# Mixture routing with both choices in one tensor, padded rows marked by a constant, and the combination table formed later

## The diff under test

The one-hot rows of both choices are written by one comparison into one tensor `hots`. The number to compare with is now a constant over tiles and experts, `expert_no`, made on GpSimd at the start, with -1 in the padded rows, so that these match no expert and need no multiplication by `valid`. The slots of both choices come from one product and one sum, and two additions write them as integers and as floats. The combination table is formed behind the slot matrices (in the second mixture behind the experts' order too), and TensorE turns it, and ScalarE copies it, behind the last expert. The 14 products on zeros behind the counts become 17.

```diff
@@ -175,8 +175,8 @@
         top_f = sb("top_f", [P, NT, 8])
         pair = sb("pair", [P, NT, 4])
         comb = sb("comb", [P, NT, E1])
-        first_hot = sb("first_hot", [P, NT, E1])
-        chosen = sb("chosen", [P, NT, E1])
+        hots = sb("hots", [P, 2, NT, E1])
+        expert_no = sb("expert_no", [P, NT, E1])
         both = sb("both", [P, NT, E1])
         before = sb("before", [P, NT, E1])
         tokens_n = sb("tokens_n", [P, E1])
@@ -192,9 +192,11 @@
         scan_b = sb("scan_b", [P, 2, E1])
         chunk_i = sb("chunk_i", [P, E1], I32)
         slot = sb("slot", [P, NT, E1])
+        by_choice = sb("by_choice", [P, 2, NT, E1])
         slot_f = sb("slot_f", [P, 2, NT])
         slot_i = sb("slot_i", [P, 2, NT], I32)
-        pad_slot = sb("pad_slot", [P, 2])
+        slot_sum = sb("slot_sum", [P, 2, NT])
+        pad_slot = sb("pad_slot", [P, 2, NT])
         below = sb("below", [P, P])
         moe_b2 = sb("moe_b2", [E1, 2, D])
         moe_b1 = sb("moe_b1", [P, 2, 64])
@@ -479,9 +481,13 @@
             pool.iota(iota_f[:], pattern=[[1, E1]], base=0, channel_multiplier=0, allow_small_or_imprecise_dtypes=True)
             link(pool.iota(chunk_from[:], pattern=[[0, E1], [P, NT]], base=0, channel_multiplier=0, allow_small_or_imprecise_dtypes=True))
             link(pool.memset(chunk_from[:, 0:RING, 0:1], -1.0))
-            link(pool.iota(pad_slot[:], pattern=[[P, 2]], base=CHUNKS * P, channel_multiplier=1, allow_small_or_imprecise_dtypes=True))
-            pool.affine_select(out=pad_slot[:], in_=pad_slot[:], compare_op=ALU.is_ge, fill=0.0, base=-LAST,
+            pool.memset(pad_slot[:, :, 0:NT - 1], 0.0)
+            link(pool.iota(pad_slot[:, :, NT - 1], pattern=[[P, 2]], base=CHUNKS * P, channel_multiplier=1, allow_small_or_imprecise_dtypes=True))
+            pool.affine_select(out=pad_slot[:, :, NT - 1], in_=pad_slot[:, :, NT - 1], compare_op=ALU.is_ge, fill=0.0, base=-LAST,
                                pattern=[[0, 2]], channel_multiplier=1)
+            link(pool.iota(expert_no[:], pattern=[[0, NT], [1, E1]], base=0, channel_multiplier=0, allow_small_or_imprecise_dtypes=True))
+            pool.affine_select(out=expert_no[:, NT - 1, :], in_=expert_no[:, NT - 1, :], compare_op=ALU.is_ge, fill=-1.0, base=LAST - 1,
+                               pattern=[[0, E1]], channel_multiplier=-1)
             pool.iota(group_f[0:1, 1, :], pattern=[[1, EGN]], base=1, channel_multiplier=0, allow_small_or_imprecise_dtypes=True)
             pool.iota(group_f[0:1, 0, :], pattern=[[-1, EGN]], base=EGN, channel_multiplier=0, allow_small_or_imprecise_dtypes=True)
             link(pool.memset(below[:], 1.0))
@@ -739,8 +745,6 @@
                 normT_half(nth, normed_T[:, 1, :])
                 act.wait_ge(S["gdiff_ready"], m + 1)
                 act.activation(pair[:, :, 1], pair[:, :, 0], ACT.Exp).then_inc(S["gexp_ready"], 1)
-                act.wait_ge(S["combT_filled"], m + 1)
-                act.activation(comb_T[0:experts, :], bank(3)[0:experts, :], ACT.Copy).then_inc(S["combT_kept"], 1)
                 act.wait_ge(S["small_loaded"], 16 * 5)
                 act.wait_ge(S["slots_ready"], m + 1)
                 Q = width // P // 4
@@ -817,6 +821,8 @@
                             run_next(None, ranked(k * RING + (RING + u + 1)))
                     for u in range(RING):
                         run_next(None, ranked(quads * RING + (RING + u + 1)) if u + 1 < RING else None)
+                act.wait_ge(S["combT_filled"], m + 1)
+                act.activation(comb_T[0:experts, :], bank(3)[0:experts, :], ACT.Copy).then_inc(S["combT_kept"], 1)
 
             halves_no = act.alloc_register("act_half")
             turned_no = act.alloc_register("act_turned")
@@ -1163,26 +1169,17 @@
                     ins = dve.max_index(top_i[:, i, :], top[:, i, :], gates[:, i, 0:experts])
                 link(ins)
                 dve.tensor_tensor(pair[:, :, 0], top[:, :, 1], top[:, :, 0], ALU.subtract).then_inc(S["gdiff_ready"], 1)
-                link(dve.tensor_copy(top_f[:], top_i[:]))
-                ch, fh, bo = (a[:, :, 0:experts] for a in (chosen, first_hot, both))
-                wide = lambda column: column[:, :, None].broadcast_to([P, NT, experts])
-                expert_no = iota_f[:, None, 0:experts].broadcast_to([P, NT, experts])
-                dve.tensor_tensor(fh, expert_no, wide(top_f[:, :, 0]), ALU.is_equal)
-                link(dve.tensor_tensor(ch, expert_no, wide(top_f[:, :, 1]), ALU.is_equal))
-                link(dve.tensor_tensor(bo, ch, fh, ALU.add))
-                valid = v_tok[:, NT - 1, 0, P:P + 1]
-                link(dve.tensor_scalar(both[:, NT - 1, 0:experts], both[:, NT - 1, 0:experts], valid, None, ALU.mult))
-                dve.sem_inc(S["chosen_ready"], 1)
+                link(dve.tensor_copy(top_f[:, :, 0:2], top_i[:, :, 0:2]))
+                each = [P, 2, NT, experts]
+                ho, by, sl = hots[:, :, :, 0:experts], by_choice[:, :, :, 0:experts], slot[:, :, 0:experts]
+                link(dve.tensor_tensor(ho, expert_no[:, None, :, 0:experts].broadcast_to(each),
+                                       top_f[:, :, 0:2].rearrange("p t v -> p v t")[:, :, :, None].broadcast_to(each), ALU.is_equal))
+                dve.tensor_tensor(both[:, :, 0:experts], ho[:, 0], ho[:, 1], ALU.add).then_inc(S["chosen_ready"], 1)
 
                 dve.wait_ge(S["gexp_ready"], m + 1)
                 link(dve.tensor_scalar(pair[:, :, 0], pair[:, :, 1], 1.0, None, ALU.add))
                 link(dve.reciprocal(pair[:, :, 2], pair[:, :, 0]))
-                link(dve.tensor_tensor(pair[:, :, 3], pair[:, :, 1], pair[:, :, 2], ALU.mult))
-                cb, sl = comb[:, :, 0:experts], slot[:, :, 0:experts]
-                dve.tensor_tensor(cb, fh, wide(pair[:, :, 2]), ALU.mult)
-                link(dve.tensor_tensor(sl, ch, wide(pair[:, :, 3]), ALU.mult))
-                link(dve.tensor_tensor(cb, cb, sl, ALU.add))
-                dve.sem_inc(S["comb_ready"], 1)
+                dve.tensor_tensor(pair[:, :, 3], pair[:, :, 1], pair[:, :, 2], ALU.mult)
 
                 dve.wait_ge(S["ranks_filled"], m + 1)
                 within = gps[:, 0:NT * experts].rearrange("p (t e) -> p t e", t=NT)
@@ -1213,14 +1210,10 @@
                     link(dve.tensor_tensor(b[:, 0:rows_, d:experts], a[:, 0:rows_, d:experts], a[:, 0:rows_, 0:experts - d], ALU.add))
                     a, b, d = b, a, 2 * d
                 link(dve.tensor_tensor(sl, sl, a[:, 0, None, 0:experts].broadcast_to([P, NT, experts]), ALU.add))
-                dve.tensor_tensor(fh, fh, sl, ALU.mult)
-                link(dve.tensor_tensor(ch, ch, sl, ALU.mult))
-                dve.tensor_reduce(slot_f[:, 0, :], fh, AX.X, ALU.add)
-                link(dve.tensor_reduce(slot_f[:, 1, :], ch, AX.X, ALU.add))
-                link(dve.scalar_tensor_tensor(out=slot_f[:, :, NT - 1], in0=slot_f[:, :, NT - 1], scalar=valid, in1=pad_slot[:],
-                                              op0=ALU.mult, op1=ALU.add))
-                link(dve.tensor_copy(slot_i[:], slot_f[:]))
-                dve.sem_inc(S["slots_ready"], 1)
+                link(dve.tensor_tensor(by, ho, sl[:, None, :, :].broadcast_to(each), ALU.mult))
+                link(dve.tensor_reduce(slot_sum[:], by, AX.X, ALU.add))
+                dve.tensor_tensor(slot_i[:], slot_sum[:], pad_slot[:], ALU.add).then_inc(S["slots_ready"], 1)
+                link(dve.tensor_tensor(slot_f[:], slot_sum[:], pad_slot[:], ALU.add))
 
                 hot_n = [0]
 
@@ -1261,6 +1254,8 @@
                     link(dve.tensor_reduce(rank_f[:], taken, AX.X, ALU.add))
                     dve.tensor_scalar(rank_i[:, 0, :], rank_f[:, 0, :], 1.0, None, ALU.max)
                     dve.tensor_copy(rank_i[:, 1, :], rank_f[:, 1, :]).then_inc(S["order_ready"], 1)
+                link(dve.tensor_tensor(by, ho, pair[:, :, 2:4].rearrange("p t v -> p v t")[:, :, :, None].broadcast_to(each), ALU.mult))
+                dve.tensor_tensor(comb[:, :, 0:experts], by[:, 0], by[:, 1], ALU.add).then_inc(S["comb_ready"], 1)
                 Q = width // P // 4
 
                 def keep_turned(turn):
@@ -1812,11 +1807,7 @@
                 pe.matmul(gps[:, 512:512 + NT * experts], ones[:], both[:, :, 0:experts], start=True, stop=True)\
                     .then_inc(S["ranks_filled"], 1)
 
-                pe.wait_ge(S["comb_ready"], m + 1)
-                for i in range(NT):
-                    ins = pe.transpose(mps[0:experts, 3 * 512 + i * P:3 * 512 + (i + 1) * P], comb[:, i, 0:experts], ident[:])
-                ins.then_inc(S["combT_filled"], 1)
-                keep_warm(14, 0)
+                keep_warm(17, 0)
                 hot_n = m * 2 * NT
                 for i in range(NT):
                     pe.wait_ge(S["hot_made"], hot_n + i + 1)
@@ -1824,7 +1815,6 @@
```

(6 more changed lines are left out.)

## The program it belongs to

```python
gate_scores = jnp.einsum('bsd,ed->bse', x, Wg) + bg
topk_scores, topk_idx = jax.lax.top_k(gate_scores, K)            # K = 2
topk_probs = jax.nn.softmax(topk_scores, axis=-1)
combine = jnp.sum(topk_probs[..., None] * jax.nn.one_hot(topk_idx, E), axis=-2)
for e in range(E):
    h = jax.nn.relu(jnp.einsum('bsd,hd->bsh', x, W1[e]) + b1[e])
    y = jnp.einsum('bsh,dh->bsd', h, W2[e]) + b2[e]
    out = out + combine[..., e:e + 1] * y
```

## Where the time went without the edit

| | before |
|---|---|
| median of 3 runs | 872.54 us (869.76 to 874.73) |
| the profiled execution | 874.47 us, span 872.5 us |
| TensorE (PE) busy | 735.5 us, 84% |
| VectorE (DVE) busy | 480.6 us, 55% |
| ScalarE (ACT) busy | 271.3 us, 31% |
| GpSimd (POOL) busy | 142.2 us, 16% |
| mean granted TensorE clock | 0.939 of full |
| routing of the first mixture, gates to last slot matrix (L1157 to L1237) | 453.70 to 466.4 us |
| routing of the second mixture | 757.28 to 772.1 us |

### Its profile

The page is one execution under the profiler, slowest core; times in us unless marked ns, Lnnn a source line. Parts: engine busy times, 40 slices in busy tenths (PEclk is TensorE's granted clock), DMA queues, the critical chain, the costliest instruction groups (busy, mean ns, idle before and its releaser), DMA issues. The chain is left out here.

```text
span 872.5 us, 13315 instructions
## 1 busy us (share of the span) xinstructions
PE 735.5 (84%) x3885; PEld 534.5 (61%) x3886; DVE 480.6 (55%) x1302; ACT 271.3 (31%) x564; POOL 142.2 (16%) x180
## 2 busy tenths in 40 slices
PE   4777888899799979998999989959788747899991
PEld 3333336587658766875677989945654523468890
DVE  4788896065426452645045222236986997763336
ACT  1556562432343243422211222201105553012220
POOL 4100002020301020112316100035010100260005
PEclk9999999999999999999999999987889967899995
DMA  9910001000200021002022464433000200029613
GB/s 346 368 49 0 0 0 49 1 1 1 106 40 1 1 85 60 1 1 113 32 97 84 156 238 172 154 128 114 1 0 1 96 1 1 0 70 362 223 36 89
DMA packets 29426, 71.47 MB, mean 82 GB/s; under 512 B 2745, under 2 KB 20802, under 8 KB 25410
## 3 DMA queue, kind: packets, MB, share of 16 engines
q1 hardware_dynamic: 27458, 65.62, 20.7%
q0 software_dynamic: 1920, 5.25, 1.9%
HBM read 56.32 MB, written 14.53 MB: 81 GB/s over the span
## 5 line engine op out<-in xcount | busy, mean ns | idle before, releaser
L1555 PEld LDWEIGHTS mps<-q_T,ff_w 128*128 128x128 f32 x736 | 88.3, 195 | 7.9 <-issue 6.5
L1555 PE MATMUL mps<-q_T,ff_w 128*128 128x128 f32 x736 | 89.4, 279 | 4.3 <-DMA ff_w<-in_moe_w 2.6
L1873 PE MATMUL gps<-ff_w,att_T 128*128 128x256 f32 x368 | 85.5, 381 | 2.1 <-ACT att_T L782 1.7
L1555 PE MATMUL mps<-normed_T,ff_w 128*128 128x512 f32 (+1 forms) x288 | 82.3, 441 | 2.7 <-DVE normed_T L921 2.7
L463 POOL TENSOR_SCALAR var_eps<-mv 128x2 f32<-128x2 f32 (+1 forms) x36 | 10.0, 277 | 447.3 <-DVE mv L895 401.6
L1555 PE MATMUL mps<-ff_w,arena 128*128 128x256 f32 x360 | 79.0, 380 | 4.3 <-ACT arena L615 4.3
L1635 PE MATMUL gps<-graph 128*128 128x512 bf16 x352 | 65.7, 317 | 13.2 <-DVE graph L991 6.9
L1555 PEld LDWEIGHTS mps<-ff_w,arena 128*128 128x128 f32 x360 | 68.0, 190 | 14.4 <-ACT arena L615 5.4
L1873 PEld LDWEIGHTS gps<-ff_w,att_T 128*128 128x128 f32 x368 | 67.4, 190 | 11.6 <-ACT att_T L782 2.4
L1555 PEld LDWEIGHTS mps<-normed_T,ff_w 128*128 128x128 f32 x288 | 44.8, 193 | 39.9 <-issue 36.3
L1282 DVE TENSOR_SCALAR att_T<-mps,moe_b 128x128 f32<-128x128 f32 x92 | 29.7, 348 | 61.5 <-PE mps L1555 61.5
(11 more groups left out here) (359 smaller groups left out, 1218.2 us busy)
## 6 DMA issues: line engine op xcount, KB each, us to landing
ff_w<-in_moe_w SPq DMA_DIRECT2D x16, 1024.0 KB, 6.9
ff_w<-in_moe_w SPq DMA_DIRECT2D x24, 512.0 KB, 5.4
ff_w<-in_ff_w SPq DMA_DIRECT2D x8, 1024.0 KB, 11.2
mix_w<-in_mix_w SPq DMA_DIRECT2D x4, 1024.0 KB, 4.8
expert_out<-arena SPq DMA_DIRECT2D x32, 128.0 KB, 1.9
expert_in<-arena SPq DMA_DIRECT2D x1, 3456.0 KB, 25.4
expert_out<-arena SPq DMA_DIRECT2D x1, 3456.0 KB, 30.5
graph<-expert_in SPq DMA_DIRECT2D x1, 1792.0 KB, 11.5
```

Of the source, the lines that this page charges most:

```text
L1555: ins = pe.matmul(out[:, c:c + w], lhsT, rhs[:, c:c + w], start=(n == 0), stop=(n == len(pairs) - 1))
L1873: ins = pe.matmul(gps[:, 512:512 + D], hid_chunk[:, j, :], wd[:, j, :], start=(j == 0), stop=(j == J - 1))
```

## Expected

The prediction took VectorE's one-after-another operations in the mixtures' routing as the bound where the change acts: 872.5 - 3.1 + 0.9 + 0.5 = 870.8 us, a gain of 0.2%, range 867.5 to 874.0 us.

## On the chip

Change in run time: -0.47%.

| | before | after |
|---|---|---|
| median of 20 runs each | 873.67 us (869.76 to 877.04) | 869.49 us (868.08 to 871.82) |
| ratio, 95% interval | | 0.9953 (0.9941 to 0.9965): 3.1 to 5.2 us less |
| the profiled execution | 874.47 us, span 872.5 us | 870.78 us, span 869.0 us |
| gates' bias addition to first slot matrix, first mixture | 7.92 us | 6.37 us |
| the same, second mixture | 9.18 us | 7.53 us |

The forecast was 870.8 us, 0.2% less; measured were 0.47% less.

A forecast was written before the change was run, and what follows sets the result against it.

The forecast's parts named there:

- 3.1 us from the routings: Routing of the two mixtures: VectorE's chain of operations gets 1.5 to 1.6 us shorter a mixture, 3.1 in all.
- 0.76 us a mixture for the table moved away: First mixture's routing: VectorE takes the finished counts 0.76 us late, behind the combination table; moving the table gives that back.
- 0.35 for the single comparison: Ahead of the counting: one comparison and no multiplication of padded rows remove about two operations, 0.35 us.
- 0.45 for the slots' end: From L1216 to the first slot matrix: product, sum and two additions need about 0.8 us instead of 1.25, saving 0.45.
- 0.9 us lost at the start: Kernel start: the new constant's iota, affine select and memset on GpSimd delay VectorE's first work by 0.9 us.
- 0.4 us lost because 17 fillers: Second mixture: 17 fillers on TensorE, begun earlier than the 14 before, may overrun the earlier slots by 0.4 us.
- 0 to 0.3 us at the mixtures' ends: Five transposes and a copy, about 1.5 us, before the bias products; mostly hidden by VectorE's 3.03 us gather wait.
- the size of the losses: Whole kernel: 0.9 us at the start plus 0.5 us more were set against the 3.1 us gain.

## Afterwards

### Why the prediction held, and by how much it was small

The main cause of the measured gain (873.67 to 869.49 us, 4.2 us) is the shorter chain of small VectorE operations between the gates and the first slot matrix: it took 7.92 and 9.18 us in the two mixtures and takes 6.37 and 7.53 us, 3.2 us less. With all of the change kept and idle copies put into VectorE's chain ahead of the counting and ahead of the slot product, so that the chains took 7.89 and 8.96 us, the kernel was back at the time of before (ratio 1.0002, 0.9984 to 1.0019), where the whole change has 0.9953 (0.9941 to 0.9965). The gap between the two intervals is 1.7 us, between the middle values 4.3 us: at least 1.7 us are shown to hang on the chain, and the rows have 3.2 us for it.

- Forecast: 3.1 us from the routings, of which 0.76 us a mixture for the table moved away, 0.35 for the single comparison and 0.45 for the slots' end. Measured 3.2 us: the sum was right, and so was each place. In the first mixture VectorE reached the counts 0.06 us after they were done instead of 0.76 (0.70 us), the stretch from the first comparison to the counting went from 0.92 to 0.53 us (0.39), and that from the slot product to the first slot matrix from 1.25 to 0.83 us (0.42). But the parts don't add up when each is made alone. With the table late alone the routings were 1.54 us shorter, with the one tensor and the constants alone 2.71 us, with both 3.2 us. VectorE has to wait for TensorE's counts anyway, and once the table takes two operations and not three it is nearly hidden in that wait, so moving it adds only 0.2 to 0.3 us a mixture to the rest of the change. In the total that can't be seen: the one tensor and the constants alone had 0.9946 (0.9928 to 0.9964), as much as everything together.
- Forecast: 0.9 us lost at the start, since a new constant stands ahead of VectorE's first work. The place was right, the size was not: 0.52 us (7.04 to 7.56 us). The iota (the instruction that writes the numbers) was priced by another of the same 128x80 that takes 0.46 us, and took 0.23 us; memset and affine select (which puts -1 in the padded rows) overlapped with their neighbours, starting 0.06 and 0.16 us ahead of the next instruction. With the constant made behind the start signal VectorE began at 7.04 us again; that the kernel's end moved with it could not be seen in nine runs (0.9960, 0.9938 to 0.9983).
- Forecast: 0.4 us lost because 17 fillers (TensorE's products on zeros behind the counts) might overrun the slots in the second mixture. Measured nothing: at the full clock they took 3.83 us and ended 1.41 us ahead of the slot products. The 4.43 us of 14 fillers before came from a half clock that this profile didn't have (granted clock 0.50 from 762.7 to 765.0 us before, and 14 fillers took 3.19 us at the full clock). With 14 fillers after the change the kernel was no slower (0.9932, 0.9907 to 0.9957), so they were not needed either.
- Forecast: 0 to 0.3 us at the mixtures' ends for the transposes and the copy. Measured 0.00 and 0.09 us; VectorE still waits 1.72 us there for the gather.

So 870.8 us was forecast and 869.49 measured, inside the range, on the right side of before. That the times lie only 1.3 us apart is in part luck: the forecast started from 872.5 us, where 20 runs of the kernel before have a median of 873.67, and the gain was forecast as 1.7 us and measured as 4.2. The step that missed is the size of the losses: 1.4 us were put against the gain, and the rows show 0.5 to 0.6. That makes 2.7 us of gain by the rows, 0.9969. The measured 0.9953 is 1.4 us more, and 0.9969 lies just outside its interval.

What the 1.4 us are stays open. They are not the three fillers: without them the ratio was 0.9932 (0.9907 to 0.9957), no slower. The one tensor and the constants alone show such an excess too (their rows account for 0.9975, measured 0.9946, 0.9928 to 0.9964), so it doesn't need the late table either. The later start isn't excluded. Alone it had 1.0002 (0.9987 to 1.0017), but 1.4 us of gain against the 0.5 us that it costs would be 0.9990, inside that interval; and the whole change without the later start, its constant made behind the start signal, had 0.9960 (0.9938 to 0.9983), where its rows account for 0.9963, so it shows no excess and can't exclude one. TensorE's granted clock isn't excluded either. Its mean over the runs was 0.941 before and 0.946 after, and within the runs of the kernel before 0.005 more goes with 1.4 to 1.7 us less. Against it stands the kernel with its chains made long again, as slow as before at a mean of 0.946, but 1.4 us less than its rows account for would be 0.9987, inside its interval too. That stages with the same instructions take more or less half-clock time when they begin elsewhere is seen in single profiles, but that the medians differ by it was not shown.

The Trainium skill, in "VectorE: DVE Perf Modes", section "The TRN2 errata — SBUF-src ops pay a fixed extra latency per instruction", says that one larger operation pays the fixed cost once and several small ones pay it each, and gives (N + 151) / 0.96 ns for a float32 addition of two tensors of N elements. For 40, 80 and 160 elements that is an estimate of 199, 241 and 324 ns; the traces have 0.20, 0.24 and 0.32 to 0.33 us, so it agrees here far below the sizes for which the page measured it. By it two comparisons in one save 0.16 us of busy time in the first mixture, an estimate too. The time from the first comparison to the sum behind it fell by 0.08 us (0.35 to 0.27), since the two unlinked comparisons had overlapped in part already; the removed multiplication gave 0.23 us more ahead of the counting, and the signal that is no longer an instruction of its own 0.08.

### What to carry to other kernels

Where an engine must wait for another's answer, price an operation by the part of it that sticks out behind the answer: removing two things that stand in the same wait gives less than their sum. In a chain of small dependent operations count operations and links, not elements: doubling 40 elements to 80 cost 0.04 us, one linked operation more costs 0.23. A constant that is first read hundreds of microseconds later belongs behind the signal that starts the other engines: VectorE then began 0.52 us earlier, though no gain at the kernel's end was resolved. And where a change is worth less than half a per cent, ask 10 or more runs of each kernel: the profiles before and after differed by up to 1.5 us in stages with the same instructions.

### What the runs showed of the hardware

Two iotas of 128x80 float32 on GpSimd took 0.45 and 0.23 us in the same kernel; their patterns differ (16 groups of 5 with step 128 inside, and 5 groups of 16 with step 1), and that this is the reason wasn't tested. Half the clock can fall where it costs nothing: in the kernel before, 14 fillers (products on zeros) of the second mixture took 4.43 us with stretches at half the clock (1.2 GHz), and the slot products behind them began when VectorE was ready, as they would have at the full clock. A wait of TensorE of 2.56 to 3.24 us for the third expert's weights was followed by stretches at half the clock in four of the eight profiled executions and by the full clock in the other four; the 32 products right behind it took 5.28 to 5.44 us in the first and 3.81 us in the second, and the first mixture's expert loop was 0.8 to 2.3 us longer. The length of the wait doesn't tell the two groups apart: 2.56 to 3.24 us with the half clock, 2.65 to 3.21 us without. The Trainium skill's page "TensorE: Matmul & The Clock Gate", Part 1, says that the number of products at the low clock varies from run to run of one kernel; the trace has one execution of each kernel and can't show the number, but the mean granted clock of the kernel before went from 0.935 to 0.950 over its runs. It ran between 869.2 and 878.1 us, with the higher mean clocks mostly in its shorter runs (correlation -0.65 and -0.62 in two groups of runs). What causes that spread was not isolated.
